# Attention stage of a ViT tower: two weight conversions take later places in the queues of ScalarE and VectorE

## The edit

On ScalarE the main part of the high halves moves from behind `h1T_out` to behind the first `probsT_out`, and so ahead of `softplus_ln`. On VectorE the main part of the low halves moves from ahead of two router steps and the first `heads_out` to behind them, and so ahead of `q_out`. The instructions are the same.

```diff
                 exps(g, 0)
                 if not start:
                     h1T_out(g - 1)
-                weights_hi(g, (0,))
                 if not last:
                     hT_out(g + 1)
                 if not start:
                     logits_out(g - 1)
                 exps(g, 1)
                 probsT_out(g, 0)
+                weights_hi(g, (0,))
                 if not start:
                     softplus_ln(g - 1)
                 weights_hi(g, (1,))
...
                 sums(g, 0)
                 mask_max(g, 1)
                 sums(g, 1)
-                weights_lo_main(g)
                 between(2)
                 heads_out(g, 0)
+                weights_lo_main(g)
                 between()
                 if not last:
                     q_out(g + 1)
```

## The computation

```python
h = tok_embed(x)                                   # (64, 36, 192)
q, k, v = split(h @ w_qkv)                         # 12 heads of 16
attn = (q @ k.T) * SCALE * (1.0 - temperature * eye)
attn = softmax(attn, axis=-1)
h = layernorm(h + (attn @ v) @ w_proj + b_proj)
scores = sqrt(softplus(h @ gate_w))                # router, top 2 of 8
gate_h = minimum(h @ w1, 10); up_h = clip(h @ w3, -10, 10)
h = layernorm(h + shared(h) + routed((silu(gate_h) * up_h) @ w2))
```

## Baseline

| | value |
|---|---|
| median of 3 runs | 682.96 us (674.51 to 683.85) |
| profiled execution | 680.14 us, its span 678.3 us |
| TensorE matmul busy | 599.7 us (88%) |
| VectorE busy | 467.0 us (69%) |
| ScalarE busy | 332.0 us (49%) |
| GpSimd busy | 211.2 us (31%) |
| TensorE share of the chain that ended last | 67% |
| attention groups 1 to 6, one group | 29.9 to 31.2 us |

### Its profile

One profiled execution on the slowest core, in us unless ns is written; L12 is line 12 of the kernel. 1 busy time (PEld: TensorE's weight loads), 2 busy tenths in 40 slices (PEclk: granted clock), 3 DMA queues, 4 the chain that ended last, 5 costly groups with the idle time before them and its releaser, 6 DMA issues.

```text
span 678.3 us, 15524 instructions
## 1 busy us (share of the span) xinstructions
PE 599.7 (88%) x4542; PEld 462.6 (68%) x4543; DVE 467.0 (69%) x1072; ACT 332.0 (49%) x596; POOL 211.2 (31%) x215
## 2 busy tenths in 40 slices
PE   4989999999999887788777999999999999999981
PEld 2767778777868676566554777777677777777761
DVE  0285777878787877786963766666666666666785
ACT  0456475656465662655332444445544444544434
POOL 1122434443435344217770121112222122221322
PEclk9989697897969866888996999999999999999996
DMA  7243435254443332522221111111111111111603
GB/s 281 59 140 102 135 107 169 67 169 131 119 133 102 105 94 90 162 60 81 87 70 38 37 40 29 40 41 41 41 40 29 41 41 41 41 40 39 221 13 104
DMA packets 56679, 57.97 MB, mean 85 GB/s; under 512 B 22816, under 2 KB 52784, under 8 KB 55376
## 3 DMA queue, kind: packets, MB, share of 16 engines
q1 hardware_dynamic: 52752, 49.63, 24.9%
q0 software_dynamic: 3904, 8.06, 3.5%
HBM read 41.83 MB, written 15.83 MB: 85 GB/s over the span
## 4 chain that ended last, share of the span: by engine, by line
PE 67%; DVE 10%; issue 8%; POOL 7%; ACT 4%; DMA 2%; SPq 0%; ACTq 0%; DVEq 0%; POOLq 0%
PE bank L679 25%; PE bank L700 11%; PE bank L540 6%; PE bank L689 6%; POOL dbuf L1487 6%; PE bank L525 5%; PE bank L551 3%; PE bank L598 3%; PE bank L610 2%; PE bank L580 2%; PE bank L667 2%; PE bank L563 2%; DMA con<-consts 1%; PE bank L613 1%; ACT W L844 1%
## 5 line engine op out<-in xcount | busy, mean ns | idle before, releaser
L679 PE MATMUL bank<-W,arena 128*128 (+1 forms) x1220 | 212.6, 331 | 0.0
L679 PEld LDWEIGHTS bank<-W,arena 128*128 128x128 f16 x1220 | 120.9, 99 | 74.7 <-issue 4.6
L700 PE MATMUL bank<-W,arena 128*128 (+1 forms) x1098 | 104.0, 251 | 9.9 <-DVE arena L1183 9.9
L1509 POOL DMA_INDIRECT ybuf<-arena,slot x43 | 41.9, 974 | 218.6 <-ACT arena L898 213.8
L700 PEld LDWEIGHTS bank<-W,arena 128*128 128x128 f16 x1098 | 94.8, 100 | 18.6 <-DVE arena L1183 10.9
L1183 DVE SCALAR_TENSOR_TENSOR arena<-bank,sct,arena 128x384 f16<-128x384 f32 x86 | 49.1, 613 | 74.6 <-ACT arena L890 74.6
L525 PE MATMUL bank<-arena,par 128*96 128x288 f32 x192 | 64.8, 432 | 10.5 <-DMA con<-consts 10.0
L1197 DVE SCALAR_TENSOR_TENSOR arena<-arena 128x384 f32<-128x384 f32 x122 | 69.6, 571 | 4.2
L884 ACT ACTIVATE arena<-bank,sct 128x384 f32<-128x384 f32 x86 | 50.0, 582 | 43.0 <-PE bank L679 41.6
L689 PE MATMUL bank<-con,arena 128*128 128x128 f32 x366 | 54.0, 282 | 12.4 <-issue 8.0
L1192 DVE TENSOR_SCALAR arena<-bank,sct 128x384 f32<-128x384 f32 x86 | 58.2, 677 | 9.1 <-PE bank L679 8.9
(11 more groups left out here) (156 smaller groups left out, 892.8 us busy)
## 6 DMA issues: line engine op xcount, KB each, us to landing
stage<-w_all SPq DMA_DIRECT2D x9, 1344.0 KB, 6.0
arena<-xT SPq DMA_DIRECT2D x8, 864.0 KB, 4.7
stage<-w_all SPq DMA_DIRECT2D x9, 768.0 KB, 5.0
arena<-dbuf SPq DMA_DIRECT2D x43, 96.0 KB, 1.9
dbuf<-arena SPq DMA_DIRECT2D x6, 679.0 KB, 7.2
W<-ybuf SPq DMA_DIRECT2D x3, 1152.0 KB, 8.4
xbuf<-arena SPq DMA_DIRECT2D x8, 216.0 KB, 2.3
arena<-xbuf SPq DMA_DIRECT2D x3, 576.0 KB, 5.7
```

The lines of the kernel that those rows point to most:

```text
L679: m = pe.matmul(bank[2 * k + n][:, 0:I // 2], xT16[:, b, lo, tail, :], W16[:, bass.ds(off + at + col, I // 2)], start=(z == 0), stop=(z == ...
L700: m = pe.matmul(bank[6][:, 0:C], hhT[:, lo, ic, :], W16[:, bass.ds(off + at + ic * C, C)], start=(ic == 0 and z == 0), stop=(ic == IC - 1 ...
```

## Timing with the edit

New time over old: 1.0278, so slower.

| | before | after |
|---|---|---|
| median | 683.16 us (10 runs, 674.51 to 687.91) | 701.88 us (10 runs, 698.16 to 703.79) |
| ratio after to before, 95% interval | | 1.0278 (1.024 to 1.0316) |
| span of the profiled execution | 678.3 us | 701.4 us |
| TensorE matmul busy | 599.7 us (88%) | 593.7 us (85%) |
| VectorE busy | 467.0 us (69%) | 462.3 us (66%) |

The account below looks back on a forecast made before the run. It took TensorE and VectorE to limit attention groups in turn. Six groups' 14 us and some 4 us for first and last gave 701 us; 4 us for the clock gave 705, 8 times in 10 between 692 and 719.

Parts of the forecast that it names:

- TensorE's wait ahead of the transposes: TensorE's 1.51 us idle before the first probability transposes, behind the logits' copy; the change was to remove about 1 us.
- VectorE's first router step waits 4 us for the logarithm: After its sums VectorE was to idle from 192.9 to 196.9, until ScalarE finished conversion, table load and logarithm.
- The low halves then cost 3.0 us a group: Behind the first heads' extraction, the low halves were to make the output projection 3.0 us later in groups like rows 2.
- 2.1 us where the clock had been low: In slow-clock groups the projection was to come 3.0 - 0.9 = 2.1 us later, as the first heads' extraction starts earlier.
- TensorE's new idle: 3 us ahead of the values, nearly 2 ahead of the projection; clock maybe 0.50 in some scores, 0 to 2 us a group.
- The idle of nearly 2 us: The part of TensorE's new idle that was forecast directly ahead of the output projection.
- 14 us for the six middle groups: Later projections in the attention groups: four groups at 2.1 us and two at 3.0 us.
- 4 us for the first and the last: The first and last attention groups were to add some 4 us to the loss.
- 4 us for the clock: Allowance over the whole kernel for TensorE's clock staying at 0.50 in some of the scores.
- the three terms: The forecast's added times: 14 us for six groups, some 4 us for first and last, 4 us for TensorE's clock.
- VectorE's chain: VectorE's work from first heads' extraction to next q, second heads and output projection; the low halves were to add 3.02 us.

## Looking back

### Why the prediction was right

The main cause of the slowdown is that VectorE now stands idle where it used to do its 3.01 us of low halves, and does them afterwards. Before, they ran while VectorE had nothing else that it could do: it had ended its sums, the router's logarithm was not there yet, and TensorE had not finished the first heads. Now that gap stays empty (3.85 us of wait in each of the six middle groups) and the 3.01 us stand behind it, in the chain from the first heads' extraction over the next group's q and the second heads' extraction to the output projection, behind which the next group's scores stand. VectorE's move by itself took the kernel from 683.54 to 704.55 us, the whole change to 701.88 us; with only half of the columns moved it took 693.25 us (684.91 before on that chip). The place alone does not do it: with the low halves still behind the heads, but ScalarE's logarithm put ahead of the conversion, VectorE waited 1.41 + 0.63 us and the kernel took 687.7 us.

- **TensorE's wait ahead of the transposes shrinks by 1 us.** It did, from 1.51 to 0.54 us, and the q projection behind it now runs at full clock (2.11 us). It bought nothing, since VectorE sets the pace from there on.
- **VectorE's first router step waits 4 us for the logarithm, because ScalarE's conversion stands ahead of it.** Measured 3.85 us: 2.55 conversion, 1.28 table load, 0.31 logarithm, on top of the two probability copies. The Trainium skill, "ScalarE: Activation LUTs", section "What ACT_TABLE_LOAD costs", has about 1283 ns for the load itself; by the 1.28 us the trace agrees. With the logarithm put ahead of the conversion, and all else as changed, the kernel took 687.7 us.
- **The low halves then cost 3.0 us a group, 2.1 us where the clock had been low.** The first is near: the group that took 29.80 us before compares with the 32.62 us of a changed group that keeps its full clock in the projection, 2.8 us more. The second was mis-sized: 31.17 us became 32.62, so 1.5 us. In the four groups with a low clock the projection had started 0.46 to 0.77 us after VectorE's extraction ended (207.06 against 206.58 us, for instance), held by TensorE's own work, and that slack was left out of the sum. Group by group, against 32.62 us for the first five, the chain cost 1.5 us three times, nothing in the group that had taken 32.67 us, 2.8 us and 4.2 us (28.29 to 32.49): 11.3 us where 14 were forecast.
- **TensorE's new idle leaves its clock at 0.50 in part of the group, 4 us in all.** It does, but during the values (4.66 to 5.49 us against 2.87) and the first products of the projection, not during the scores. In one group the granted clock was 0.85 from 211 to 213 us and 0.50 from 213 us on, while the 3.27 us of idle ahead of the values ran from 212.26 us. By these figures the clock fell near 212.4 us (an estimate), as that idle began. Before it lies a wait of 1.94 us ahead of the second half's heads, which the prediction did not name. The idle of nearly 2 us that it expected ahead of the projection did not show, as the slow values filled it. Four of the six distances between groups, those whose projection began below full clock (1.09 to 1.49 us for its first four products against 0.86), are 0.9 to 1.4 us above the 32.62 us, 4.8 us in all. This bounds the clock's share of the 16.1 us, and it is a consequence of VectorE's lateness: with three more products of constants in the idle time the values ran at full clock in three of the six groups, the projection still waited 1.78 us for VectorE there, and the kernel took 702.73 us. With the logarithm put ahead of the conversion the values ran near half clock too (4.69 to 5.49 us), and the kernel took 687.7 us.
- **14 us for the six middle groups, 4 us for the first and the last, 4 us for the clock.** The six distances grew by 16.1 us with the clock's part in them (18 forecast), the first and last group by 3.8 us. So the three terms came to 19.9 us instead of 22: 2.7 less for VectorE's chain, 0.2 less for the first and the last group, 0.8 more for the clock. The forecast of 705 us lies 3.1 us above the measured 701.88 us. The remaining 1 us of that is the difference between the profiled executions and the medians. That the clock's 4 us came so near is partly luck, as they were meant for the scores.
- **What the prediction did not see:** ScalarE's move is not needed for the loss. It named the logarithm's late arrival as what empties the gap. With ScalarE's list as before, VectorE waited 1.66 us for the logarithm and then 2.21 us for the first heads, 3.87 us in all: the same hole. ScalarE's move alone cost 7.5 us (691.08 us), so the two parts do not add up.

Left open: 3.2 us of the difference between the two profiled executions lie behind the attention stage. The experiments' profiled executions took 411.5 to 419.2 us from the last group's projection to the end. The three kernels with 417.8 to 419.2 us all have long attention stages, but the one with the longest (twelve products as filler) has 414.4 us. Whether this is scatter or follows from the change is not shown.

### What to carry to other kernels

Work that depends on little is worth most in front of a wait: there it is free. What it costs behind the wait depends on how much of the wait then stands empty: with 3.85 us empty in each group the kernel lost 18.7 us, with 1.41 and 0.63 us it lost about 4 us (687.7 against 683.54), though the work stood in the same place. Before moving such a filler, list everything that the engine will wait for next (here the logarithm and the heads), since taking away one wait only shows the other. On an engine that runs its list in order, an instruction that another engine's first step waits for should not stand behind a long conversion that nobody is waiting for yet.

### What the runs showed of the hardware

GpSimd's normalisation of the second half (L1442, 108x576) got faster by leaving VectorE's company. Its row of the kernel before and that of the kernel after (duration min/median/max in ns):

```profile
L1442 POOL TENSOR_TENSOR arena<-arena x16: 1154/2466/3948, 35.9 to 252.7; 108x576 f32<-108x576 f32 x16
```

```profile
L1442 POOL TENSOR_TENSOR arena<-arena x16: 1152/1154/1156, 35.7 to 269.2; 108x576 f32<-108x576 f32 x16
```

Before, it ran beside the 3.02 us of low halves and took up to 3.95 us; after, it falls into VectorE's empty gap and always takes 1.15 us. Beside half of the low halves (1.62 us) it took 2.54 us. In the other direction VectorE's router step L1053, which stood right behind the low halves, shrank from 1.13 to 0.17 us. The Trainium skill, "SBUF — State Buffer", section "SBUF: two separate sides", says that VectorE's operations with two inputs in SBUF and GpSimd's operations that read SBUF take turns on one port pair, each holding it for a whole instruction. By the durations of the low halves, which have two such inputs, and of L1442 the trace agrees. 22.0 of the 22.2 us less of GpSimd's busy time are this (40.5 against 18.5 us), and they gained nothing in the middle groups, because TensorE did not wait for the step there.

TensorE's clock did not follow each idle in the same way. In the kernel before, the 1.51 us of idle that ended at 191.18 us were followed by 0.82 from 191 to 193 us and 0.50 from 193 us on, in the q projection. After the 1.56 us of idle ahead of the projection at 144.69 us the clock stayed at 1.00. Why the two differ is open.
